# Two batches of a first layer as rounded products, and the last batch's gathers moved forward

## The diff under test

Layer 0 of batches 2 and 3 is computed as three products of rounded parts. GpSimd makes the high and low parts of W0 and of the context of these two batches at the start, in ring halves that are still free; the loads of ring chunks 6 and 8 then wait until layer 0 has read them. The low parts of weight chunks 1 and 3 move from VectorE to GpSimd, and so does that of h tile 3; those of h tiles 12 and 13 move the other way. The indices of batch 3 are stored ahead of its values, VectorE makes batch 3's row indices before its last y tiles and puts its last y values before the statistics of batch 2, and GpSimd's follows and gathers are reordered. ScalarE rounds weight chunk 3 earlier.

```diff
--- before.py
+++ after.py
@@ -452,6 +452,9 @@
         W1p = wide
         inner_parts = wide
         sil = hexp
+        W0p = ring[:, 8, HI, :].rearrange("p (v d) -> p v d", v=2)
+        ctxp = {2: ring[:, 6, HI, :].rearrange("p (v n) -> p v n", v=2),
+                3: ring[:, 8, LO, :].rearrange("p (v n) -> p v n", v=2)}
         a_abs = yexp[0:H, 1, 0:4 * FO].rearrange("p (j o) -> p j o", j=4)
 
         main.close()
@@ -548,6 +551,8 @@
         r_lo = sem("r_lo")
         r_lo_dve = sem("r_lo_dve")
         h_done = sem("h_done")
+        l0_hi = sem("l0_hi")
+        l0_lo = sem("l0_lo")
         h_exp = sem("h_exp")
         h_neg = sem("h_neg")
         h_rest = sem("h_rest")
@@ -609,8 +614,8 @@
         def dn_ring(e, j):
             return PER_E * e + (KINDS if e else FIRST_KINDS).index(("D", j))
 
-        R_LO_DVE = (1, 3, 5, 6, 7, 8, 11, 15, 19, 20, 23)
-        H_LO_DVE = (0, 1, 2, 3, 9, 10, 14, 15)
+        R_LO_DVE = (5, 6, 7, 8, 11, 15, 19, 20, 23)
+        H_LO_DVE = (0, 1, 2, 9, 10, 12, 13, 14, 15)
         IN_LO_DVE = (4, 5, 6, 7, 8, 9, 10, 11)
         BELOW_DVE = (0, 2)
 
@@ -682,6 +687,10 @@
                         sp.wait_ge(in_read, (KC - 1) * (e - 1) + 2)
                     else:
                         sp.wait_ge(down_done, B * (e + 1))
+                elif r == 6:
+                    sp.wait_ge(h_done, KC * 3)
+                elif r == 8:
+                    sp.wait_ge(h_done, KC * B)
                 kind, c = kind_of(r)
                 src = gate_up_t[r // PER_E, c] if kind == "G" else down_t[r // PER_E, c]
                 sp.dma_start(ring_raw[:, r % RING, LO, :], src).then_inc(ring_loaded[r % RING], 16)
@@ -767,8 +776,8 @@
             store_y(10)
             store_y(11)
             load_r(8)
+            store_f(3)
             store_y(12)
-            store_f(3)
             store_y(13)
             store_y(14)
             store_y(15)
@@ -827,6 +836,19 @@
             nc.gpsimd.affine_select(out=ident[:, :], in_=ident[:, :], compare_op=ALU.not_equal, fill=1.0, base=0,
                                     pattern=[[-1, P]], channel_multiplier=1).then_inc(consts_made, 1)
 
+            def l0_parts(n, loaded, raw, parts):
+                pool.wait_ge(loaded, 16)
+                nc.gpsimd.tensor_copy(parts[:, HI, :], raw).then_inc(l0_hi, 1)
+                pool.wait_ge(l0_hi, n + 1)
+                nc.gpsimd.tensor_tensor(parts[:, LO, :], raw, parts[:, HI, :].bitcast(F32), ALU.subtract)\
+                    .then_inc(l0_lo, 1)
+
+            def w0_parts():
+                l0_parts(0, w_loaded[0], W0_f[:, :], W0p)
+
+            def ctx_parts(n, b):
+                l0_parts(n, ctx_loaded[b], ctxT[:, b, :], ctxp[b])
+
             def r_low(r):
                 pool.wait_ge(r_hi, r + 1)
                 nc.gpsimd.tensor_tensor(ring[:, r % RING, LO, :], ring_raw[:, r % RING, LO, :],
@@ -880,14 +902,19 @@
                 nc.gpsimd.partition_all_reduce(allmax[:, :], rowmax[:, :], P, RMAX).then_inc(all_made, 1)
                 nc.gpsimd.partition_all_reduce(allsum[:, :], rowsum[:, :], P, RSUM).then_inc(all_made, 1)
 
+            w0_parts()
+            ctx_parts(1, 3)
+            h_low(0, 3)
+            ctx_parts(2, 2)
             h_low(1, 0)
             h_low(1, 1)
             h_low(1, 2)
             r_low(0)
             h_low(1, 3)
             follow(0, 0)
+            r_low(1)
+            h_low(2, 0)
             r_low(2)
-            h_low(2, 0)
             gather(0, 0)
             follow(0, 1)
             follow(1, 0)
@@ -895,35 +922,34 @@
             follow(0, 2)
             x2_inverse(0, 0)
             follow(1, 1)
+            r_low(3)
             gather(1, 0)
-            h_low(3, 0)
-            h_low(3, 1)
             gather(1, 1)
             gather(0, 1)
             follow(2, 0)
             x2_inverse(0, 1)
             follow(2, 1)
-            follow(0, 3)
+            r_low(4)
             gather(2, 0)
-            gather(0, 2)
-            follow(1, 2)
-            r_low(4)
-            x2_inverse(0, 2)
             follow(3, 0)
             follow(3, 1)
-            follow(1, 3)
+            x2_inverse(0, 2)
             gather(3, 0)
             gather(3, 1)
             gather(2, 1)
             x2_inverse(0, 3)
+            follow(1, 2)
+            x2_inverse(1, 0)
+            gather(0, 2)
+            x2_inverse(1, 2)
             gather(1, 2)
             follow(2, 2)
-            x2_inverse(1, 0)
-            follow(2, 3)
             follow(3, 2)
-            x2_inverse(1, 2)
             gather(2, 2)
             gather(3, 2)
+            follow(0, 3)
+            follow(1, 3)
+            follow(2, 3)
             x2_inverse(2, 0)
             gather(0, 3)
             gather(2, 3)
@@ -1143,6 +1169,7 @@
             h_below(3, 1)
             act.wait_ge(y_made, 7)
             seed(12)
+            r_high(3)
             y_exp_of(8)
             y_exp_of(9)
             h_high(3, 0)
@@ -1151,7 +1178,6 @@
             y_exp_of(10)
             act.wait_ge(h_made, 14)
             seed(13)
-            r_high(3)
             act.wait_ge(y_made, 10)
             seed(14)
             h_below(3, 2)
@@ -1466,7 +1492,6 @@
             w_low(2)
             find_row(0, 0)
             h_low(0, 2)
-            h_low(0, 3)
             h_value(1, 0)
             find_row(0, 1)
             find_top(0, 2)
@@ -1489,7 +1514,6 @@
             find_row(1, 1)
             find_row(1, 2)
             h_value(2, 0)
-            r_low(1)
             find_top(2, 0)
             find_row(1, 3)
             h_value(2, 1)
@@ -1516,11 +1540,12 @@
             y_value(8)
             find_row(2, 3)
             y_value(9)
+            h_low(3, 0)
             find_top(3, 0)
             rows(2)
             y_value(10)
+            h_low(3, 1)
             find_row(3, 0)
-            r_low(3)
             find_top(3, 1)
             x2_stats(0, 1)
             turned_low(0, 0)
@@ -1537,42 +1562,42 @@
             turned_low(0, 1)
             find_top(3, 3)
             find_row(3, 3)
+            rows(3)
             y_value(12)
             y_value(13)
-            rows(3)
+            y_value(14)
+            y_value(15)
             x2_stats(0, 2)
-            y_value(14)
             x2_moments(0, 2)
             first_inner(0)
-            y_value(15)
             normalize(0, 2)
             r_low(5)
             r_low(6)
             turned_low(0, 2)
             first_inner_low(0)
             first_inner(1)
-            r_low(7)
             x2_stats(0, 3)
             x2_moments(0, 3)
             x2_stats(1, 0)
             x2_stats(1, 1)
             normalize(0, 3)
+            x2_moments(1, 0)
+            x2_moments(1, 1)
+            x2_stats(1, 2)
+            x2_stats(1, 3)
             first_inner_low(1)
-            x2_moments(1, 0)
-            x2_stats(1, 2)
-            x2_moments(1, 1)
-            x2_stats(1, 3)
             x2_moments(1, 2)
-            turned_low(0, 3)
+            x2_moments(1, 3)
             normalize(1, 0)
             normalize(1, 1)
+            first_inner(2)
+            turned_low(0, 3)
             output(0, 0)
-            x2_moments(1, 3)
+            normalize(1, 2)
+            normalize(1, 3)
+            r_low(7)
             x2_stats(2, 0)
             x2_moments(2, 0)
-            first_inner(2)
-            normalize(1, 2)
-            normalize(1, 3)
             x2_stats(2, 1)
             turned_low(1, 0)
             turned_low(1, 1)
@@ -1686,6 +1711,14 @@
         def _(pe):
             def layer0(b, c):
                 n = KC * b + c
+                if b >= 2:
+                    if c == 0:
+                        pe.wait_ge(l0_lo, 3)
+                    for j, (w, v) in enumerate(TERMS):
+                        last = nc.tensor.matmul(bank[Z_BANK[n]][:, :], W0p[:, w, c * P:(c + 1) * P], ctxp[b][:, v, :],
+                                                start=(j == 0), stop=(j == 2))
+                    last.then_inc(h_done, 1)
+                    return
                 if c == 0:
                     pe.wait_ge(ctx_loaded[b], 16)
                 if n == 0:
```

## The computation

```python
def gat_layer(x, adj, W, a_self, a_neigh, b):
    feat = jnp.einsum('nf,hfo->hno', x, W)
    e = leaky_relu(attn_self[:, :, None] + attn_neigh[:, None, :], 0.2)
    e = e + MASK_VAL * (1.0 - adj)[None, :, :]          # MASK_VAL = -1e10
    alpha = softmax(e, axis=-1)
    out = jnp.einsum('hnm,hmo->hno', alpha, feat) + b[:, None, :]
    return elu(...)                                       # heads side by side: 512 features
# adj is layernorm(x): the mask leaves, for each row, the one column where x is largest
x = x + gat_layer(gat_layer(ctx, layernorm(x), W0, ...), layernorm(x), W1, ...)
# four experts, expert e for the rows with row % 4 == e
gu = einsum('bgeh,ehd->bged', layernorm(x) by expert, gate_up_proj)
out = einsum('bgei,eih->bgeh', silu(gate) * up, down_proj)
x = x + out
```

## Baseline

| what | before |
|---|---|
| median of 3 runs (lowest to highest) | 208.3 us (207.94 to 209.2) |
| the profiled execution, its own time | 209.65 us |
| span of its trace | 207.9 us |
| TensorE busy, share of the span | 199.5 us, 96% |
| VectorE busy | 152.9 us, 74% |
| ScalarE busy | 99.7 us, 48% |
| GpSimd busy | 105.3 us, 51% |
| granted TensorE clock, mean | 0.997 of full speed |
| layer 0: 32 matmul instructions, TensorE busy | 15.5 us |
| low part of a weight chunk on GpSimd (128x1024), mean | 2.53 us |
| the same on VectorE, mean | 1.45 us |
| low part of an h tile on GpSimd (128x512), mean | 1.44 us |

### Its profile

The page is one execution under the profiler, slowest core; times in us unless marked ns, Lnnn a source line. Parts: engine busy times, 40 slices in busy tenths (PEclk is TensorE's granted clock), DMA queues, the critical chain, the costliest instruction groups (busy, mean ns, idle before and its releaser), DMA issues.

```text
span 207.9 us, 2694 instructions
## 1 busy us (share of the span) xinstructions
PE 199.5 (96%) x858; PEld 155.9 (75%) x858; DVE 152.9 (74%) x306; ACT 99.7 (48%) x157; POOL 105.3 (51%) x82
## 2 busy tenths in 40 slices
PE   7989999999999999799999999999999999999991
PEld 3448768687788878568888888888888888888870
DVE  0399999979899664689898999986377292861832
ACT  3699999986964725206063126204591323142100
POOL 2000389585985957776665782404940105458200
PEclk9999999999999999999999999999999999999998
DMA  5999939366774932736999676999591547640106
GB/s 173 382 421 406 423 116 238 119 152 202 152 115 147 200 99 33 118 54 186 305 298 355 138 151 188 309 404 264 145 289 61 224 183 214 168 175 0 54 0 210
DMA packets 19810, 40.88 MB, mean 197 GB/s; under 512 B 3280, under 2 KB 7376, under 8 KB 18768
## 3 DMA queue, kind: packets, MB, share of 16 engines
q1 hardware_dynamic: 16688, 36.20, 52.2%
q0 software_dynamic: 2816, 4.20, 13.4%
q10 hardware_dynamic: 288, 0.26, 0.4%
HBM read 30.16 MB, written 8.40 MB: 186 GB/s over the span
## 4 chain that ended last, share of the span: by engine, by line
PE 54%; DMA 16%; DVE 13%; issue 5%; ACT 5%; POOL 5%; POOLq 0%; SPq 0%
PE bank L1765 31%; PE bank L1779 16%; DMA x_sb<-y_table,ff_row 8%; DMA y_table<-val 4%; DMA wide_raw<-in_W_t 3%; PE bank L1726 3%; DVE top L1295 3%; PE bank L1752 3%; DVE found L1299 3%; DVE hexp L1270 2%; DVE val L1289 2%; POOL x_sb L857 2%; ACT hexp L970 1%; POOL ff_row L845 1%; POOL ring L832 1%
## 5 line engine op out<-in xcount | busy, mean ns | idle before, releaser
L1765 PE MATMUL bank<-acts,ring 128*128 128x512 f32 x288 | 66.8, 390 | 0.0
L1765 PEld LDWEIGHTS bank<-acts,ring 128*128 128x128 f32 x288 | 53.9, 188 | 11.3 <-DVE ring L1250 0.2
L1701 PE MATMUL bank<-wide,acts 128*128 128x512 f32 x192 | 48.0, 405 | 0.2 <-DVE acts L1278 0.2
L832 POOL TENSOR_TENSOR ring<-ring_raw,ring 128x1024 fp32r<-128x1024 f32 x13 | 32.8, 2531 | 26.5 <-ACT ring L963 15.4
L1701 PEld LDWEIGHTS bank<-wide,acts 128*128 128x128 f32 x192 | 35.8, 188 | 11.1 <-issue 3.3
L1779 PE MATMUL bank<-ring,wide 128*128 128x512 f32 x144 | 33.7, 390 | 0.0
L857 POOL DMA_INDIRECT x_sb<-y_table,ff_row x16 | 27.0, 1690 | 10.2 <-DVE found L1299 3.7
L963 ACT CAST ring<-ring_raw 128x1024 fp32r<-128x1024 f32 x24 | 25.0, 1051 | 14.7 <-DMA ring_raw<-in_gate_up_t 7.4
L1779 PEld LDWEIGHTS bank<-ring,wide 128*128 128x128 f32 x144 | 27.0, 188 | 5.6
L1726 PE MATMUL bank<-ring,first_xnT 128*128 128x512 f32 x96 | 23.6, 396 | 0.5 <-DVE first_xnT L1332 0.5
L838 POOL TENSOR_TENSOR acts<-hexp,acts 128x512 fp32r<-128x512 f32 x8 | 10.8, 1439 | 22.2 <-ACT acts L987 22.2
(11 more groups left out here) (88 smaller groups left out, 233.0 us busy)
## 6 DMA issues: line engine op xcount, KB each, us to landing
ring_raw<-in_gate_up_t SPq DMA_DIRECT2D x16, 512.0 KB, 7.1
x_sb<-in_x SPq DMA_DIRECT2D x4, 1024.0 KB, 13.3
ring_raw<-in_down_t SPq DMA_DIRECT2D x8, 512.0 KB, 8.4
y_table<-val SPq DMA_DIRECT2D x16, 256.0 KB, 4.1
out<-x_sb SPq DMA_DIRECT2D x16, 256.0 KB, 4.3
val<-in_x SPq DMA_DIRECT2D x4, 1024.0 KB
acts_raw<-blocks SPq DMA_DIRECT2D x32, 64.0 KB, 2.5
ctxT<-in_ctx_t SPq DMA_DIRECT2D x4, 256.0 KB, 7.0
```

The costliest lines, as they stand in the source:

```text
L832: nc.gpsimd.tensor_tensor(ring[:, r % RING, LO, :], ring_raw[:, r % RING, LO, :], ring[:, r % RING, HI, :].bitcast(F32), ALU.subtract).the ...
L1701: last = nc.tensor.matmul(bank[Y_BANK[n]][:, :], hT[:, b % 2, c, w, t * P:(t + 1) * P], W1p[:, c, v, :], start=False, stop=(c == KC - 1 an ...
L1765: last = nc.tensor.matmul(bank[(UP_BANK if half else GATE_BANK)[KC * e + c]][:, :], ring[:, r % RING, w, col:col + P], xnT[:, (e - 1) % 2, ...
```

## On the chip

The edit cost 6.1% of the run time.

The change made the kernel slower: 221.73 us median of six executions (219.86 to 224.0) against 208.75 us (207.94 to 209.43) before. The ratio is 1.0606, with a 95% interval of 1.0541 to 1.0672. The profiled execution took 223.03 us itself; its span is 221.2 us, 13.3 us over that of before.

The account below looks back on a forecast made before the run. The prediction took TensorE to bound the kernel. Gains of 1.6 and 1.5 us less 0.7 us of new waits gave 2.4 us, so 205.9 us, 1.2% faster, with a range of 204.2 to 208.2 us.

Parts of the forecast that it names:

- TensorE bounds the kernel, and from 91 us on the chain is only its own work, so only what happens before 92 us counts: Whole kernel: TensorE is busy 199.5 of 207.9 us, so the change is worth what it takes off TensorE before 92 us.
- Layer 0's products get 0.20 us shorter each: Layer 0 on TensorE: eight products take 0.72 us each in place of 0.92, a gain of 1.6 us.
- The last batch's gathers come 2 to 3 us earlier and 1.5 us of idle time goes: GpSimd's gathers from 79.34 us come sooner; TensorE's idle 1.21 and 0.48 us before 92 us shrink by 1.5 us.
- A stall of 0.5 us near 58 us, because a 2.5 us subtraction stands ahead of a gather on GpSimd: TensorE's matmuls at 59.22 us: VectorE's low part follows the delayed gather; 0.5 us of new stall, slack 0.7 us.
- 0.2 us of waiting for layer 0's new operands at 22 us: Before TensorE reaches layer 0 of batch 2 near 22.4 us: six GpSimd operations needed, about 0.2 us more.
- The strongest way to the other side: Second batch's first gather slips 2.5 us, stalling TensorE near 58 us; another 1 us wait at 22 us: 210.3 us.

## Looking back

### Why the prediction was wrong

The main cause of the slowdown is the place of GpSimd's index reads for experts 2 and 3: the change put them right ahead of the gathers that need them. With only the six index reads moved up and all else of the change kept, gathers too, the kernel took 213.8 us (1.0253 times the kernel before) in place of 221.7 us (1.0606). With only GpSimd's order changed in the kernel before it took 220.75 us (216.51 to 223.84) against 209.11 us (207.48 to 213.25). The second cause, worth 1.0218 (1.0097 to 1.034) by itself, is that subtractions which GpSimd took over or runs earlier now fall beside VectorE operations that TensorE waits for, and hold them up.

Step by step:

- **TensorE bounds the kernel, and from 91 us on the chain is only its own work, so only what happens before 92 us counts: this step failed.** The chain of waits names what ended last, and says nothing of how little slack the work beside it has. The diff rewrote GpSimd's list up to about 120 us, and the prediction priced none of it past the last batch's gathers. There an index read issued at 94.67 us kept its gather back to 102.86 us, VectorE stood 8.84 us at the statistics behind it, and TensorE 7.53 us at 123.47 us. In the kernel before, VectorE's result for this step was ready 2.4 us ahead of its use (110.99 and 113.36 us); a gather issued 8.8 us later was more than that could take. Between 101 and 128 us the kernel lost 9.4 of its 13.3 us.
- **Layer 0's products get 0.20 us shorter each: right as a duration.** From the start of the first changed product to that of the sixth TensorE took 15.67 us (21.98 to 37.65 us) in place of 16.70 (22.39 to 39.09), 0.21 us less for each of the five. As a gain in time it did not show: the kernel before with only this part of the change gave 1.0087 (1.0022 to 1.0152). Its trace has one new wait of 0.81 us near 133 us; the rest of what was lost is open.
- **The last batch's gathers come 2 to 3 us earlier and 1.5 us of idle time goes: half right.** The first of them was issued 1.2 us earlier, at 78.17 us, though TensorE was 4.2 us behind by then, and of the waits of 1.21 and 0.48 us, 0.51 us was left in the same stretch. But a TensorE that comes 3 us later would wait less for the same gathers, so how much of this is owed to the order is not shown.
- **A stall of 0.5 us near 58 us, because a 2.5 us subtraction stands ahead of a gather on GpSimd: right engine, wrong path, mis-sized.** The 0.5 us doesn't follow from its own terms: 2.5 us less 2.20 us of idle time leaves 0.3 us, under the slack of 0.7 us, and the two shorter subtractions that GpSimd lost had stood behind that gather. The gather was only 0.7 us later (51.15 for 50.42 us). The cost came through VectorE: the normalization beside the subtraction took 2.71 us in place of 0.54, and the h low part at 62.81 us took 3.60 us in place of 0.68. TensorE waited 2.39 and 1.43 us for them, and the nine matmuls behind the first wait took 3.76 us for 2.21 of an equal group, at a lower granted clock. With the moved low parts put back the normalization took 0.54 us again; the h low part still took 3.58 us, beside the subtraction of weight chunk 4, whose place the change had moved up. The Trainium skill, SBUF — State Buffer, section Who interferes with whom, says that VectorE and GpSimd share a pair of ports under an exclusive lock: a `tensor_scalar` can enter a two-port mode that needs it, an operation with two inputs in SBUF contends with a GpSimd operation that reads SBUF, and the one that comes second waits until the other is done. The traces agree that each of the two ends within 0.6 us of the end of the subtraction beside it; by the recorded starts, though, both of VectorE's came first (48.57 against 48.62 us, 62.81 against 63.47 us).
- **0.2 us of waiting for layer 0's new operands at 22 us:** none showed; GpSimd had them ready at 21.70 us, and TensorE took them up at 21.98.
- **The strongest way to the other side** let the first gather of batch 1 slip by a whole subtraction of 2.5 us, with 1 us more at 22 us. It had the right subtraction, and sent it through the gather queue. Its 210.3 us (its terms give 208.3 - 1.6 + 2.5 + 1 = 210.2) was still 11 us short of the time.

### What to carry to other kernels

A dependent pair of DMAs (an index read, then the gather by it) needs its distance in the queue kept when a list is reordered: look up how long the first takes to land under load, and put other work of that length between them. That the busiest engine never waits in a span doesn't say that the engines beside it have slack there: before moving a step of another engine, compare when its result is made with when it is needed, up to the last step that the diff touches. Before moving an elementwise operation from VectorE to GpSimd, look at what VectorE will run in those microseconds; its own operations can be slower by more than it was relieved of.

### What the runs showed of the hardware

- An index read took 2.4 to 8.3 us to land in the changed kernel, 4.2 us in the median; the two issued at 94.67 and 95.97 us took 7.0 us in the median, beside a 1 MB load issued at 94.79 us. In the kernel before the median is 3.7 us. With the moved low parts put back the same two took 8.0 us in the median, at 91.91 and 93.22 us. The load as the reason was not tried. The Trainium skill, DMA: Bandwidth & Descriptors, section Queues, rings and completion order, says that each DMA engine takes turns between its queues packet by packet; no run here separates that.
- Behind some waits TensorE's clock was lower, and behind others of the same length it wasn't. TensorE did nothing from about 116 us, and its granted clock fell to 0.50, the 1.2 GHz level, from 120 us to 126 us, past its restart at 123.5 us. The windows of the changed kernel (us, engines' busy time, granted clock, DMA share, GB/s):

```profile
120.00:122.00 2.00, 0.00 (x0) 0.00 (x0) 2.00 (x1) 1.18 (x2) 1.71 (x1) 0.50 1.02 255
...
124.00:126.00 2.00, 2.00 (x6) 1.58 (x5) 1.53 (x3) 0.00 (x0) 1.82 (x2) 0.50 0.41 71
```

  Behind its wait of 2.39 us at 51.42 us the clock was 0.50 too, and nine matmuls took 3.76 us. With GpSimd's order put back the wait at the same step was 2.42 us, the clock stayed at 1.00, and the nine took 2.31 us. The windows behind these waits, changed kernel and then order put back:

```profile
52.00:54.00 2.00, 2.00 (x7) 1.61 (x6) 2.00 (x5) 2.00 (x4) 1.69 (x2) 0.50 0.33 27
```

```profile
52.00:54.00 2.00, 1.67 (x10) 1.49 (x11) 2.00 (x5) 1.12 (x3) 1.64 (x2) 1.00 0.00 0
```

- VectorE's h low part at 62.81 us started 0.66 us before GpSimd's subtraction (63.47 us) and was still held until 66.41 us, in this trace and, with the same shape, in that of the kernel before with only these subtractions moved (63.18 and 63.84 us). The Trainium skill, SBUF — State Buffer, section SBUF: two separate sides, says that the one that starts first gets the shared ports for its whole instruction; by the starts in this trace that would be VectorE's, so the trace differs. An index read ran on GpSimd when VectorE's operation started (62.43 to 63.45 us), but the same operation at 53.71 us took 0.68 us beside a gather that GpSimd issued from 53.03 us on. The spans of GpSimd are rough; what held it first was not tried and stays open.
